# Scores of a vision transformer layer in one block of four strips, and ranks, slots and scatter of a group one step later

### What does this kernel compute?

```python
h = tok(x)                                         # patches @ W + b, class token, positions
q, k, v = split(ln(h) @ Wq + bq), ...              # 16 heads of 16
att = softmax(mask(q @ k.T / sqrt(16)))            # causal, per image
y = concat(att @ v) @ Wo + bo
h = h + ln(y) * gamma + beta
t = ln(h)
p = softmax(t @ switch_w + switch_b)
e = argmax(p)                                      # the expert of each token
out = h + max(p) * (gelu(t @ w1[e] + b1[e]) @ w2[e] + b2[e])
```

### What does the change do?

The scores of a group are written in one block: the four masks, then the four strips of the first half of the heads, then those of the second; both of its signals come in the second. The counting product of group t - 5 stands behind the embedding of step t, where that of group t - 4 stood at the end of step t. On VectorE the ranks and slots of group t - 5 stand behind the second normalization of step t, both halves of the maxima in a row, and the picks behind the attention rows. GpSimd scatters the ids of group t - 5 in step t. Seven steps are unrolled where it was five, and the last group postponed is counted, placed and scattered in the finish. The part on FULL and the loads of weights keeps the order of loads and spreads them differently over the steps.

```diff
@@ -230,7 +230,7 @@
         SOURCE_STEPS = 15
         START_PRODUCTS, WAIT_PRODUCTS, FETCH_PRODUCTS = 8, 6, 17
         LAST = GROUPS + 4
-        FULL = 5
+        FULL = 7
         STEADY = RING + 1
         TURNS = (BLOCKS - 2 - STEADY) // RING
 
@@ -345,9 +345,9 @@
 
             for t in range(FULL):
                 step(t, t % 2)
-            with sp.Fori(0, (GROUPS - FULL) // 2 - 1) as turn:
-                for i in range(2):
-                    step(turn * 2 + FULL + i, (FULL + i) % 2)
+            for t in range(FULL, GROUPS - 2):
+                load_weights(early + t - FULL)
+                step(t, t % 2)
             for n in range(WEIGHT_LOADS - 2, WEIGHT_LOADS):
                 load_weights(n)
             for t in range(GROUPS - 2, LAST):
@@ -396,11 +396,12 @@
                     fill_payload(t - 4, place)
                 if runs(t, 1):
                     add_beta(t - 1)
-                if runs(t, 4):
-                    scatter_ids(t - 4, place)
+                if runs(t, 5):
+                    scatter_ids(t - 5, 1 - place)
 
             def finish():
 
+                scatter_ids(G - 3, 1)
                 fill_payload(G - 2, 0)
                 fill_payload(G - 1, 1)
                 scatter_ids(G - 2, 0)
@@ -667,21 +668,20 @@
                              start=(k == 0), stop=(k == KE - 1))
                 ins.then_inc(v_made, 1)
 
-            def score(g, half):
-
-
-                if half == 0:
-                    pe.wait_ge(k_copied, g + 1)
-                for r in (2 * half, 2 * half + 1):
+            def score(g):
+
+                pe.wait_ge(k_copied, g + 1)
+                for r in range(4):
                     if later(g):
                         pe.wait_ge(probsT_made, 4 * g - 3 + r)
                     mm(scores[r][0:T, 0:4 * T], ident_b, causal, start=True, stop=False, skip_group_check=True)
                 for c in range(KE):
                     two = slice(2 * c * T, 2 * (c + 1) * T)
-                    for r in (2 * half, 2 * half + 1):
+                    for r in range(4):
                         ins = mm(scores[r][0:T, two], qT[32 * r:32 * r + 32, c * T:(c + 1) * T],
                                  kT[32 * r:32 * r + 32, two], start=False, stop=True, skip_group_check=True)
-                ins.then_inc(scored, 1)
+                        if c == 1 and r % 2 == 1:
+                            ins.then_inc(scored, 1)
 
             def turn_probs(g):
                 for r in range(4):
@@ -750,6 +750,8 @@
             def step(t, place):
                 if runs(t, 0) and not (isinstance(t, int) and t == 1):
                     embed(t)
+                if runs(t, 5):
+                    count(t - 5)
                 if isinstance(t, int) and t == 0:
                     embed(1)
                     pe.wait_ge(embed_loaded, 16 * EMBED_LOADS)
@@ -782,21 +784,18 @@
                 if runs(t, 4):
                     turn_normed2(t - 4, place, t - 4)
                 if runs(t, 1):
-                    score(t - 1, 0)
+                    score(t - 1)
                 if early:
                     turn_normed(t)
                 if runs(t, 4):
                     route(t - 4)
                 if runs(t, 2):
                     project_out(t - 2)
-                if runs(t, 1):
-                    score(t - 1, 1)
-                if runs(t, 4):
-                    count(t - 4)
 
             def finish():
 
 
+                count(G - 3)
                 turn_probs(G)
                 weigh(G, (G + 1) % 2)
                 turn_inverse(G)
@@ -1075,6 +1074,8 @@
                     normalize(t)
                 if runs(t, 4):
                     normalize2(t - 4, place)
+                if runs(t, 5):
+                    place_rows(t - 5, 1 - place)
                 if runs(t, 1):
                     if isinstance(t, int) and t == 1:
                         dve.wait_ge(attn_loaded, 16 * ATTN_LOADS)
@@ -1087,19 +1088,13 @@
                     d_row_moments(t - 3)
                 if runs(t, 1):
                     find_top(t - 1, 0)
+                    find_top(t - 1, 1)
+                if runs(t, 2):
+                    attention_rows(t - 2)
                 if runs(t, 4):
                     pick(t - 4)
                 if runs(t, 2):
-                    attention_rows(t - 2)
-                if runs(t, 1):
-                    find_top(t - 1, 1)
-                if runs(t, 4):
-                    rank_rows(t - 4, place)
-                if runs(t, 2):
                     row_stats(1, attn[0:T, :], attn_made, t - 2, c_stats)
-                if runs(t, 4):
-                    keep_own_rank(t - 4)
-                    set_slots(t - 4, place)
                 if runs(t, 2):
                     row_moments(1, t - 2, c_stats, c_moments)
 
@@ -1118,6 +1113,7 @@
                 widen_inverse(G)
                 inverse_deviations(GROUPS + 1)
                 normalize2(G - 2, 0)
+                place_rows(G - 3, 1)
                 divide(G)
                 add_residual(G - 1)
                 d_row_moments(G - 1)
```

### What does the profiler show before the change?

The page is one execution under the profiler, slowest core; times in us unless marked ns, Lnnn a source line. Parts: engine busy times, 40 slices in busy tenths (PEclk is TensorE's granted clock), DMA queues, the critical chain, the costliest instruction groups (busy, mean ns, idle before and its releaser), DMA issues. The chain is left out here.

```text
span 347.9 us, 7620 instructions
## 1 busy us (share of the span) xinstructions
PE 296.8 (85%) x2188; PEld 253.3 (73%) x2189; DVE 176.2 (51%) x633; ACT 161.1 (46%) x674; POOL 91.0 (26%) x118
## 2 busy tenths in 40 slices
PE   7589999999999999969732608999999999999980
PEld 6387788778688687766521607999999899999970
DVE  1544766878877887876778300423323223223120
ACT  1028678768778688685502002443322244322410
POOL 0010001032022021130212245055554455553211
PEclk9869999999999999995555765999999999999996
DMA  7983773662351472010111112011112111122000
GB/s 238 262 330 107 319 280 120 285 188 73 116 185 39 150 241 80 13 29 0 27 28 27 27 29 74 22 45 62 47 45 78 48 45 60 45 63 60 15 33 15
DMA packets 10632, 34.38 MB, mean 99 GB/s; under 512 B 2666, under 2 KB 3144, under 8 KB 8428
## 3 DMA queue, kind: packets, MB, share of 16 engines
q1 hardware_dynamic: 7532, 27.31, 22.7%
q0 software_dynamic: 3072, 6.74, 6.8%
HBM read 29.28 MB, written 4.78 MB: 98 GB/s over the span
## 5 line engine op out<-in xcount | busy, mean ns | idle before, releaser
L601 ACT ACTIVATE big<-bank,b_sb 128x128 f32<-128x128 f32 x136 | 38.7, 370 | 66.1 <-PE bank L846 66.1
L511 ACT ACTIVATE big<-bank,top 111x111 f32<-111x111 f32 x176 | 59.5, 384 | 16.9 <-DVE top L955 16.9
L860 PE MATMUL bank<-expert_weights,big 128*128 x272 | 61.6, 380 | 0.7 <-issue 0.7
L860 PEld LDWEIGHTS bank<-expert_weights,big 128*128 128x128 f32 x272 | 50.4, 190 | 7.3 <-issue 1.1
L511 ACT ACTIVATION_READ_ACCUMULATOR big<-bank,top 111x1 f32 x176 | 41.9, 238 | 0.0
L846 PEld LDWEIGHTS bank<-xT,attention_weights 128*128 128x128 f32 x288 | 35.9, 203 | 0.4
L846 PE MATMUL bank<-xT,attention_weights 128*128 128x128 f32 x288 | 35.9, 286 | 0.0
L392 POOL DMA_INDIRECT ids_dram<-token_now,slot x11 | 15.3, 1387 | 73.9 <-DVE slot L1042 52.2
L451 POOL DMA_INDIRECT out_dram<-big,target x17 | 17.0, 1002 | 62.1 <-DVE big L1239 62.1
L1229 DVE TENSOR_TENSOR ffn_sum<-bank,b_sb 128x256 f32<-128x256 f32 x17 | 7.2, 425 | 49.9 <-PE bank L860 49.9
L1209 DVE COPY attention_weights<-expert_weights 128x2048 f32 x9 | 11.0, 1227 | 40.2 <-PE bank L846 39.1
(11 more groups left out here) (114 smaller groups left out, 456.1 us busy)
## 6 DMA issues: line engine op xcount, KB each, us to landing
expert_weights<-in_experts_dram SPq DMA_DIRECT2D x16, 1024.0 KB, 7.8
front<-in_patches_dram SPq DMA_DIRECT2D x10, 333.0 KB, 5.4
rows_dram<-payload SPq DMA_DIRECT2D x11, 222.9 KB
b_sb<-in_b_dram SPq DMA_DIRECT2D x1, 1024.0 KB, 9.2
front<-in_w_embed_dram SPq DMA_DIRECT2D x3, 256.0 KB, 4.3
attention_weights<-in_w_qk_dram SPq DMA_DIRECT2D x1, 512.0 KB
rows_sb<-in_rows_dram SPq DMA_DIRECT2D x1, 512.0 KB, 4.8
big<-in_masks_dram SPq DMA_DIRECT2D x1, 344.3 KB
```

The lines of the kernel that those rows point to most:

```text
L511: ins = nc.scalar.activation(probs[0:T, n * T:(n + 1) * T], scores[r][0:T, j * T:(j + 1) * T], ACT.Exp, bias=top[0:T, n:n + 1], accum_out= ...
L601: ins = nc.scalar.activation(hT[r % 2][:, f * P:(f + 1) * P], p_hT[r % 2][half][:, j * P:(j + 1) * P], ACT.Gelu_apprx_tanh, bias=b1_sb[:, ...
L860: ins = mm(p_ffn[(r - 1) % 2][:, 0:EMBED], hT[(r - 1) % 2][:, f * P:(f + 1) * P], W[:, ds(W2_AT + e * KH * EMBED + f * EMBED, EMBED)], sta ...
```

### What were the times without the change?

| | |
|---|---|
| median of 3 runs | 349.52 us (348.54 to 349.56) |
| the profiled execution's own time | 349.73 us |
| its span in the profile | 347.9 us |
| TensorE products, busy | 296.8 us (85% of the span) |
| VectorE, busy | 176.2 us (51%) |
| ScalarE, busy | 161.1 us (46%) |
| GpSimd, busy | 91.0 us (26%) |
| 108 to 126 us alone: TensorE, VectorE, ScalarE, busy | 17.53, 14.57, 15.03 of 18 us |

### What did the forecast say?

A loop through TensorE, ScalarE and VectorE, as long as TensorE's work, was taken to bound the kernel. Loop 8 us, finish 0.9, early steps 0.5: about +9.5, giving 359 us, 8 in 10 between 354 and 366.

### Did it help?

The edit cost 9.4% of the run time.

The changed kernel takes 382.62 us (median of 4 runs, 378.89 to 383.94), against 349.54 for the kernel before: a ratio of 1.0936, 95% interval 1.0893 to 1.098, or 33 us more. The forecast was 359, with a range to 366.

What follows compares the result with a forecast made beforehand.

Steps and rivals of the forecast that it cites:

- Patch loads are also queued behind row writes that now come a step later: In the transfer queue: patch loads wait behind row writes that come a step later; priced at nothing.
- The four strips at once: TensorE's scores: with four strips in flight, 0.9 us less for each of 11 score blocks.
- That this would not help: The TensorE time saved in the scores lies mostly behind the point that releases the first maxima.
- the first maxima: VectorE's maxima of the first half: released about 0.3 us later, since all four masks and strips now precede them.
- the turn of the normalized rows waits for ranks now made in the same step: On TensorE: ranks now follow the second normalization, so the turn and the scores behind it come 0.9 us later.
- The loop: Maxima to maxima through TensorE, ScalarE and VectorE, 13.3 us: grows 1.2 us less about 0.1, 8 us in steps 5 to 11.
- the sum for all but the queue: Whole kernel: loop growth, postponed group in the finish and later early maxima, about +9.5 us, with the queue at nothing.
- the two steps ahead of them: Early steps: the later maxima add 0.5 us.
- behind the eleventh scores: The finish: the postponed group adds about 0.9 us.
- The other side: TensorE alone sets the step, the wait fits into the time saved, 339.6 us; chance of faster 0.07.

### Why was the prediction wrong?

The direction was right and the size was not: 359 us forecast, 382.62 measured.

The main cause of the outcome is a transfer queue held up. A group's row write needs its probability, a reciprocal of 0.15 us; the change makes it a step later, while SyncE's list still has that group's row write ahead of the next patch load. SyncE stands before the write, the patches are issued 5.4 to 7.8 us after the embedding that frees their place, where it had been 0.2, and TensorE waits 25.6 us for them in five steps, and then embeds at a lower clock (10.0 us more in five embeddings). With the row writes alone put a step later, the changed kernel took 359.52 us and not 382.62: 23.1 of the 32.8 us that lie between it and the kernel before, at 349.87 us in the runs made with the experiments. With nothing but that reciprocal moved in the kernel before, it took 373.69 us, 23.8 more.

The rows from which the hold could have been priced are in the kernel before: the turn of the normalized rows, the embedding behind it, and the patch loads with their KB and their median us from issue to landing.

```profile
103.06 0.41 PE L645 MATMUL bank<-ident,normed 111*128 111x111 f32 x2
...
107.80 2.82 PE L634 MATMUL bank<-front 128*111 128x256 f32 x12
...
front<-in_patches_dram SPq DMA_DIRECT2D x10, 333.0 KB, 5.4
```

Point by point:

- "Patch loads are also queued behind row writes that now come a step later; I price that at nothing." This is the step that failed. The mechanism was seen and put at nothing without a reason; it measured 23.1 us taken out of the change and 23.8 put alone into the kernel before. That it costs something was in the trace: in the kernel before, the normalized rows (turned at 103.06 us) came 4.7 us ahead of the next embedding (107.80), and a patch load took 5.4 us at the median from issue to landing, so a load that waits for what stands behind the normalization is late. By these rows alone it is late by 0.7 us a step, an estimate; with no weights ahead, embeddings waited 2.75 and 3.00 us in the changed kernel, where a patch load took 6.7 us to land at the median. So the rows showed that there is a price, and not its size.
- Not seen at all: in steps 7 and 8 the change issues a load of weights ahead of the patches, where it stood behind them. That costs no wait while patches are issued early, and much once they are late: with the weights of steps 7 to 9 put behind the patches in the changed kernel, 372.45 us, 10.2 us less.
- Not in the sum either: the clock behind a wait. In the changed kernel, behind waits of 2.75 to 8.02 us, the embedding ran at mean granted clocks of 0.63 to 0.50.
- The four strips at once were right: the score products fell from 23.1 to 12.0 us, 1.0 us a block against 0.9 forecast, with the scores in one block as the only change.
- That this would not help was right: the scores in one block alone made the kernel 4.7 us slower (354.58), with the first maxima 0.38 us later behind the first mask in a step looked at (0.3 forecast). Not all of it is that lateness: in the profile an embedding at a lower clock takes 1.7 us more (4.50 and not 2.81), and the first projections of an early step 1.6 us more (3.56 and not 1.95).
- That the turn of the normalized rows waits for ranks now made in the same step was right: with the row writes a step later, and so without the hold, TensorE waited 0.46 to 0.93 us for them in each of six steps, 4.0 us in all. The loop grew less than forecast: from the fourth group's scores to the eleventh's, which is steps 5 to 11, it took 99.14 us against 93.78 in the kernel before, 5.4 more where 8 were forecast.
- That the sum for all but the queue, 9.5 us, meets the 9.65 left without the hold is in part luck. The profiled execution of that kernel, with the row writes a step later, is the slowest of its four, and its span is 11.9 us longer than that of the kernel before: 5.36 in steps 5 to 11, 0.77 in the two steps ahead of them (0.5 forecast), 2.07 behind the eleventh scores (0.9 forecast), and 3.70 before the second scores (42.03 us against 38.33), which no term names. There TensorE waited 4.99 us for the masks' load where it had been 2.35; why was not tested. In the finish, a row write a step later makes the last normalization wait 4.39 us, and what that costs at the end was not measured.
- The other side, that TensorE alone sets the step and the time falls to 339.6 us, is refuted: with the scores in one block alone, 11.1 us less TensorE work in them went with 4.7 us more time.

### What carries over to other kernels?

When a signal is moved to a later step, follow it to every engine that waits for it, and then read down that engine's list: an issuer that waits ahead of one transfer holds all that stand behind it, whatever they need. Price such a hold from rows, by the slack between the late signal and the next use of the held data, less the transfer's time to landing with what is queued ahead of it. Work taken off the busiest engine was worth nothing here, where a loop through its neighbours was just as long, so look first for the wait that would replace it.

### What did the hardware show that was not expected?

Behind waits of TensorE of about 3 us the same embedding took 2.81 to 5.46 us. In the changed kernel it took 4.33 and 4.50 us behind 2.75 and 3.00 us, the first at a mean granted clock of 0.63, and 5.46 us behind 8.02 us without products, at 0.50 throughout. With the weights put behind the patches it took 5.46 us, at 0.50 throughout, behind only 2.84 us, and then 2.81 us, at 1.00, behind 3.01 us. With the scores alone in one block, it took 4.50 us at 0.61 behind waits of 0.98 and 0.47 us with the counting between them, and 2.81 us at 1.00 behind the same two, 0.99 and 0.45, two steps on. So the length of the last wait does not say what clock the products behind it get; what else does was not tested.
